# Head scores of the second layer from 32-row groups of one tile, in place of a block-diagonal copy

## The chip, the cores and the metric

The kernel runs on one core of a Trainium2 chip. The metric is the device time of one execution in microseconds (us). The core's engines run side by side and wait for each other through semaphores: PE (matrix products; PEld is its loading of the stationary operand), DVE (vector), ACT (activations), POOL (a second, slower elementwise engine) and SP, whose queue starts the transfers here.

## The reference

Eight batches of 128 tokens with 128 features pass through two layers. Layer 0 is a small attention over a context, a router over three experts and a gate. Layer 1 has 16 heads of 8 features each, first over the tokens and then over the context:

```python
q = q.reshape(B, N, NH, hd).transpose(0, 2, 1, 3)
attn_w = softmax(einsum('bhqd,bhkd->bhqk', q, k) * scale, axis=-1)
attn_out = einsum('bhqk,bhkd->bhqd', attn_w, v)
x = x + gate_a[:, None] * (attn_out.reshape(B, N, H) @ W_proj + b_proj)
q_c = _ln(x) @ W_qc + b_qc                 # then the same with k_c, v_c of the context
x = x + c_attn_out @ W_cproj + b_cproj
x = x + gate_m[:, None] * (gelu(x_norm2 @ W_mlp1 + b_mlp1) @ W_mlp2 + b_mlp2)
```

## The kernel before

**Order.** The program is written by hand, engine by engine. One list of steps (START, then ITEM for each of 16 items with SIDE_WORK put between its steps, then END) gives every engine its order; an engine takes the steps that it has a part in. An item is one batch of one of the two attentions of layer 1: items 0 to 7 the tokens, items 8 to 15 the context. A step such as `("scores", 1, 0)` is PE's part for the next item (ahead by 1), chunk 0; `("scores_out", 1, 0)` is what DVE does with it.

**Slots.** The queries and keys of layer 1 stand in a tile `slots`, split into a high and a low half so that the products keep their precision in the one-pass format F32R. In it the 128 rows are four groups of 32: row group j holds, for one head, 4 slots of 8 features, and the free dimension holds four columns of heads (c) and 128 tokens. So head (c, j) is 32 rows of column c.

**Scores.** For each item PE makes the scores twice. `scores_` (L593) makes them with queries as rows, four chunks of 128x512 in three banks in turn; DVE takes each row's maximum from a chunk (L911), `guard` (L920, L921) writes the 16 maxima as a high and a low half, PE turns them (L601), DVE copies the result to `guard_t` (L928). `probs1_` (L614) makes the scores with keys as rows, and four products with `head_sel` (L617) add the maxima to the same bank, so that ACT can take the exponent at once (L1103, L1106); POOL forms the low half (L1192). `mix_` (L633, L634) multiplies with the values, 32 small products, and DVE divides (L940 to L944).

**The block diagonal.** A chunk takes four heads in one product over all 128 rows. For this the moving operand is `diag`, which holds the slots of four heads side by side, zero outside each head's 32 rows. POOL zeroes it once (`anchor_`, L1163), and SP's queue copies the slots of each item into its diagonal blocks, four transfers an item and four more at each half (L1239, L1246). There are two of these buffers in turn, so SP waits for `scores_made` and `scores_t_made` of earlier items, and PE waits for the transfers at chunk 0 of each item.

**Start.** POOL also makes `pair_sel` from the identity (L1147), and ACT spreads it into `head_sel` (L998). DVE's step `norm` (L765) writes `hat`, the normalised tokens, from the reciprocal deviation that POOL makes (L1159); PE turns `hat` (L374).

## Time and profile before

| what | value |
|---|---|
| median of 2 runs | 239.12 us (238.36 to 239.89) |
| the profiled execution, its own time | 239.51 us |
| its span, first to last instruction | 237.7 us |
| PE busy | 197.0 us (83%) |
| DVE busy | 165.7 us (70%) |
| ACT busy | 137.5 us (58%) |
| POOL busy | 107.5 us (45%) |

The profiled execution is 0.39 us longer than the median, and its time is 1.8 us more than its span. PE's busy time counts the modelled tail of each product, so that 83% is more than the array's use. The 16 items lie between 79.8 and 216.7 us.

### The profile page before, as it was taken

To read this page: it belongs to the slowest core of one execution; us is meant where nothing else is said; L and a number is where in the kernel's file an instruction comes from. 1 tells how busy PE (TensorE), PEld (TensorE's weight loads), DVE (VectorE), ACT (ScalarE), POOL (GpSimd) and SP (SyncE) were. 2 spreads that over 40 slices of the span, in tenths; PEclk is the share of its full clock that TensorE was granted. 3 is DMA by queue.
4 is the path that set the end of the run, shared out by engine and by line. 5 is a ranking of instruction groups with operands and counts; after the bars stand their busy time and mean duration, and the time that the engine had idled before them with its cause. 6 is when DMAs were issued, how large, how long until landed. Compare 5 with 4: busy or idle time off the path is not lost.

```text
span 237.7 us, 4248 instructions
## 1 busy us (share of the span) xinstructions
PE 197.0 (83%) x1457; PEld 126.9 (53%) x1457; DVE 165.7 (70%) x389; ACT 137.5 (58%) x290; POOL 107.5 (45%) x111
## 2 busy tenths in 40 slices
PE   1709999998999899767878888889969888869995
PEld 0306865585445587535345554555635556555583
DVE  6892579096514598986459896889897798973432
ACT  5013528733576634654447766686648776768551
POOL 1690029133200054853037773578565487876200
PEclk9999999999999999977999999999999999979999
DMA  6970000000001531300045402044321344100002
GB/s 180 410 319 0 0 4 0 1 0 3 0 0 33 118 72 43 85 7 3 0 103 116 94 8 60 23 92 91 90 57 32 90 91 91 44 4 0 3 0 88
DMA packets 7269, 14.59 MB, mean 61 GB/s; under 512 B 1488, under 2 KB 1872, under 8 KB 7120
## 3 DMA queue, kind: packets, MB, share of 16 engines
q1 hardware_dynamic: 7248, 14.32, 21.8%
q8 instruction: 12, 0.20, 0.3%
q14 instruction: 9, 0.07, 0.1%
HBM read 5.40 MB, written 0.52 MB: 25 GB/s over the span
## 4 chain that ended last, share of the span: by engine, by line
PE 46%; DVE 35%; issue 9%; DMA 4%; ACT 2%; SPq 1%; POOL 1%; DVEq 0%; ACTq 0%
DVE hat L765 8%; DVE guard L911 8%; PE banks L374 5%; PE banks L449 4%; PE banks L450 4%; PE banks L558 3%; PE banks L593 3%; PE banks L684 3%; PE banks L675 3%; DVE bn L751 3%; DMA res<-in_x_dram 2%; PE banks L550 2%; PE banks L514 2%; DVE guard_pair L920 2%; PE banks L614 2%
## 5 line engine op out<-in xcount | busy, mean ns | idle before, releaser
L1192 POOL TENSOR_TENSOR arena<-arena 128x512 f16<-128x512 f32 x64 | 73.4, 1167 | 37.7 <-ACT arena L1106 37.7
L1103 ACT ACTIVATE arena<-banks 128x512 f32<-128x512 f32 x64 | 38.7, 604 | 24.3 <-PE banks L617 24.1
L911 DVE TENSOR_REDUCE guard<-banks 128x4 f32<-128x512 f32 x64 | 41.2, 683 | 8.1 <-PE banks L593 7.7
L1106 ACT ACTIVATE arena<-banks 128x512 f16<-128x512 f32 x64 | 38.7, 604 | 0.0
L614 PE MATMUL banks<-diag,slots 128*128 128x512 f32 x64 | 30.5, 476 | 2.7 <-issue 1.9
L593 PE MATMUL banks<-diag,slots 128*128 128x512 f32 x64 | 29.1, 490 | 2.6 <-DVE res L870 0.8
L617 PE MATMUL banks<-guard_t,head_sel 128*128 128x128 bf16 x256 | 26.7, 229 | 0.0
L617 PEld LDWEIGHTS banks<-guard_t,head_sel 128*128 128x128 bf16 x256 | 15.3, 102 | 15.0 <-issue 13.0
L1184 POOL CAST vals<-vrest 128x512 bf16<-128x512 f32 x4 | 2.8, 707 | 43.6 <-DVE vrest L903 43.6
L765 DVE TENSOR_SCALAR hat<-res,moments,rstd 128x128 f32<-128x128 f32 x32 | 19.5, 870 | 3.5 <-POOL rstd L1159 3.5
L1092 ACT CAST slots<-banks 128x512 fp32r<-128x512 f32 x24 | 13.5, 592 | 12.4 <-PE banks L560 12.1
L1038 ACT ACTIVATE arena<-banks,abias 128x128 f32<-128x128 f32 x56 | 15.7, 376 | 5.1 <-PE banks L450 4.8
L1157 POOL TENSOR_SCALAR var_eps<-moments 128x4 f32<-128x4 f32 (+1 forms) x11 | 2.5, 231 | 34.8 <-DVE moments L754 34.5
L558 PE MATMUL banks<-high,slot_sel 128*128 128x512 f32 x32 | 14.6, 457 | 4.2 <-DVE low L881 1.4
L614 PEld LDWEIGHTS banks<-diag,slots 128*128 128x128 f32 x64 | 12.8, 200 | 7.7 <-issue 4.4
L374 PE MATMUL banks<-ident,hat 128*128 128x128 f32 x40 | 7.9, 326 | 10.5 <-DVE hat L765 10.5
L633 PE MATMUL banks<-vals,arena 128*128 128x25 bf16 x256 | 15.0, 174 | 0.3 <-issue 0.3
L633 PEld LDWEIGHTS banks<-vals,arena 128*128 128x128 f16 x256 | 14.1, 96 | 1.6 <-issue 1.6
L634 PE MATMUL banks<-vals,arena 128*128 128x25 bf16 x256 | 15.0, 174 | 0.0
L593 PEld LDWEIGHTS banks<-diag,slots 128*128 128x128 f32 x64 | 11.4, 193 | 5.6 <-issue 1.5
L634 PEld LDWEIGHTS banks<-vals,arena 128*128 128x128 f16 x256 | 13.8, 96 | 0.0
L374 PEld LDWEIGHTS banks<-ident,hat 128*128 128x128 f32 x40 | 5.6, 167 | 14.7 <-DVE hat L765 13.7
(146 smaller groups left out, 393.8 us busy)
## 6 DMA issues: line engine op xcount, KB each, us to landing
diag<-slots SPq DMA_DIRECT2D x48, 128.0 KB, 2.4
diag<-slots SPq DMA_DIRECT2D x32, 64.0 KB, 2.0
hidden_sb<-in_hidden_w_dram SPq DMA_DIRECT2D x1, 1348.5 KB, 8.5
layer_sb<-in_layer_dram SPq DMA_DIRECT2D x1, 768.0 KB, 10.7
late_sb<-in_late_dram SPq DMA_DIRECT2D x1, 640.0 KB, 11.9
res<-in_x_dram SPq DMA_DIRECT2D x2, 256.0 KB, 4.3
arena<-in_ctx_turned_dram SPq DMA_DIRECT2D x1, 512.0 KB, 5.6
ctx_tok<-in_ctx_dram SPq DMA_DIRECT2D x1, 512.0 KB, 9.3
```

Of the source, the lines that this page charges most:

```text
L374: last = pe.transpose(o[:, j * P:(j + 1) * P], src[:, b0 + j, :], ident[:, :])
L558: pe.matmul(o, slot_sel[:, k, c].rearrange("p j s d -> p (j s d)"), high[:, n % 2, :], start=True, stop=False)
L593: pe.matmul(o, slots_q[:, b, c, :], diag[:, (i - 1) % NR, 1, :, c, :], start=True, stop=True).then_inc(S["scores_made"], 1)
L614: pe.matmul(o, slots_k[:, b, c, :], diag[:, i % NR, 0, :, c, :], start=True, stop=False)
L617: last = pe.matmul(o[:, j * P:(j + 1) * P], head_sel[:, c * HC + j, :], guard_t[:, i % 2, :], start=False, stop=(j == HC - 1))
L633: pe.matmul(at, ph[:, i % 2, c, j * P:(j + 1) * P], vals[:, a, b, h, :], start=True, stop=False)
L634: last = pe.matmul(at, pl[:, i % 2, c, j * P:(j + 1) * P], vals[:, a, b, h, :], start=False, stop=True)
L765: last = dve.tensor_scalar(hat[:, k % 2, j, :], t[:, b0 + j, :], moments[:, n, j, 0:1], rstd[:, n, j:j + 1], ALU.subtract, ALU.mult)
L911: dve.tensor_reduce(guard[:, i % 2, c * HC:(c + 1) * HC], by_batch(bank(("scores", i, c))), AX_X, ALU.max, negate=True).then_inc(S["scores ...
L1103: act.activation(pf[:, n % PR, :], bank(("probs1", i, c)), ACT.Exp, scale=SCALE1)
L1106: act.activation(ph[:, i % 2, c, :], bank(("probs1", i, c)), ACT.Exp, scale=SCALE1)\
L1192: pool.tensor_tensor(pl[:, i % 2, c, :], pf[:, n % PR, :], ph[:, i % 2, c, :], ALU.subtract)\
```

## The change

`diag`, its zeroing and all its transfers go, with their semaphores. The scores are made straight from `slots`: a product takes one head's 32 rows as stationary operand and the same 32 rows as moving operand, 128 columns, so a chunk of 512 columns is four products in place of one. A chunk is now one row group j with its four columns c (before it was one column with its four groups), and `head_sel`, `guard_pair` and `guard_t` are laid out by row group to match. `scores_` makes two chunks at a time, alternating between their two row groups and writing to two banks; it claims both banks first. `probs1_` makes a chunk from one row group: four products of scores, then four with `head_sel`. `pair_sel` is made by two reductions on DVE in place of a sum on POOL.

```diff
-        diag = sb("diag", [P, NR, 2, HC, NC, P], F32R)
-        pair_sel = sb("pair_sel", [P, NH])
-        head_sel = sb("head_sel", [P, NH, P], BF16)
+        pair_sel = sb("pair_sel", [P, NC])
+        head_sel = sb("head_sel", [P, NC, P], BF16)
+        pair_part = sb("pair_part", [P, NC, HC])
...
-                bank = [0, 1, 2][(i * NC + c) % 3]
-                o = claim(("scores", i, c), "scores_read", i * NC + c + 1, [bank])
-                pe.matmul(o, slots_q[:, b, c, :], diag[:, (i - 1) % NR, 1, :, c, :],
-                          start=True, stop=True).then_inc(S["scores_made"], 1)
+                if j % 2 == 0:
+                    pair = [claim(("scores", i, j + u), "scores_read", i * NC + j + u + 1, [(i * NC + j + u) % 3])
+                            for u in range(2)]
+                    for c in range(NC):
+                        for u in range(2):
+                            at = rows_of(j + u)
+                            last = pe.matmul(pair[u][:, c * P:(c + 1) * P], slots_q[at, b, c, :], slots_k[at, b, c, :],
+                                             start=(c == 0), stop=(c == NC - 1))
+                            if c == NC - 1:
+                                last.then_inc(S["scores_made"], 1)
...
-                    pe.wait_ge(diag_in[i % NR], 16 * HC * (i // NR + 1))
...
-                pe.matmul(o, slots_k[:, b, c, :], diag[:, i % NR, 0, :, c, :],
-                          start=True, stop=False)
                 for j in range(HC):
-                    last = pe.matmul(o[:, j * P:(j + 1) * P], head_sel[:, c * HC + j, :], guard_t[:, i % 2, :],
+                    pe.matmul(o[:, j * P:(j + 1) * P], slots_k[at, b, j, :], slots_q[at, b, j, :],
+                              start=(j == 0), stop=False)
+                for j in range(HC):
+                    last = pe.matmul(o[:, j * P:(j + 1) * P], head_sel[at, j, :], guard_t[at, i % 2, :],
                                      start=False, stop=(j == HC - 1))
...
+            rows = ident[:, :].rearrange("p (j y s c) -> p y c j s", j=HC, y=4, s=2, c=NC)[:, 0]
+            link(dve.tensor_reduce(pair_part[:], rows, AX_X, ALU.add))
+            dve.tensor_reduce(pair_sel[:], pair_part[:], AX_X, ALU.add).then_inc(S["pair_sel_made"], 1)
...
-                link(dve.tensor_copy(guard_pair[:, i % 2, 0:NH], guard[:, i % 2, :]))
-                dve.tensor_tensor(guard_pair[:, i % 2, NH:2 * NH], guard[:, i % 2, :], guard_pair[:, i % 2, 0:NH],
-                                  ALU.subtract).then_inc(S["guard_ready"], 1)
+                g = guard[:, i % 2, :].rearrange("p (j c) -> p j c", c=NC)
+                t = guard_pair[:, i % 2, :].rearrange("p (j x) -> p j x", j=HC)
+                link(dve.tensor_copy(t[:, :, 0:NC], g))
+                dve.tensor_tensor(t[:, :, NC:2 * NC], g, t[:, :, 0:NC], ALU.subtract).then_inc(S["guard_ready"], 1)
...
-            def anchor_(_):
-                pool.memset(diag[:].rearrange("p r s j c n -> p (r s j c n)").bitcast(F32), 0.0)\
-                    .then_inc(S["diag_zero"], 1)
...
-                    for j in range(HC):
-                        at = slice(j * 4 * D, (j + 1) * 4 * D)
...
-                        sp.dma_start(to.bitcast(F32), src.bitcast(F32)).then_inc(diag_in[n % NR], 16)
```

POOL's queue at the start, before the change: the two makings of `rstd` for the tokens, the zeroing of `diag`, then the first of the context.

```order
L1157 TENSOR_SCALAR var_eps<-moments 128x4
L1159 TENSOR_TENSOR rstd<-var_eps,power 128x4
L1163 MEMSET diag 128x8192
L1157 TENSOR_SCALAR var_eps<-moments 128x4
L1159 TENSOR_TENSOR rstd<-var_eps,power 128x4
```

POOL's queue at the same place after the change:

```order
L1159 TENSOR_SCALAR var_eps<-moments 128x4
L1161 TENSOR_TENSOR rstd<-var_eps,power 128x4
L1159 TENSOR_SCALAR var_eps<-moments 128x4
L1161 TENSOR_TENSOR rstd<-var_eps,power 128x4
L1167 CAST row_parts<-rows 128x512
```

The zeroing is gone, and what stood behind it has moved up; nothing took its place.

PE's queue in an item without side work (item 3 and the next item's scores), before the change: the turning of the maxima (L601), two chunks of scores (L593), then chunks of `probs1_` (L614 with its four L617) and of scores in turn.

```order
L601 MATMUL banks<-ident_h,guard_pair 128x128
L593 MATMUL banks<-diag,slots 128x512 x2
L614 MATMUL banks<-diag,slots 128x512
L617 MATMUL banks<-guard_t,head_sel 128x128 x4
L593 MATMUL banks<-diag,slots 128x512
L614 MATMUL banks<-diag,slots 128x512
L617 MATMUL banks<-guard_t,head_sel 128x128 x4
L593 MATMUL banks<-diag,slots 128x512
```

PE's queue at the same place after the change, where the turning is L602, the scores are L592 and `probs1_` is L615 and L618:

```order
L602 MATMUL banks<-ident_h,guard_pair 128x128
L592 MATMUL banks<-slots 128x128 x8
L615 MATMUL banks<-slots 128x128 x4
L618 MATMUL banks<-guard_t,head_sel 128x128 x4
L592 MATMUL banks<-slots 128x128 x8
L615 MATMUL banks<-slots 128x128 x4
L618 MATMUL banks<-guard_t,head_sel 128x128 x4
```

A chunk of 512 columns has become four products of 128, and the fourth chunk of scores has moved ahead of the second chunk of `probs1_`, to stand with the third.

## Rows read from the trace of the kernel before

**Rows 1.** The timeline's columns (start, us, engine, line, operation, idle before), all engines, the start.

```profile
2.58 0.43 SPq L1210 DMA_DIRECT2D hidden_sb<-in_hidden_w_dram  x1
...
7.36 3.75 PE L412 MATMUL banks<-arena,kq_w 128*128 128x512 f32 x4 [2.53 <-DMA arena<-in_ctx_turned_dram]
7.90 0.87 DVE L751 BATCH_NORM_STATS2 bn<-res 128x6 f32<-128x128 f32 x4 [1.04 <-DMA res<-in_x_dram]
9.10 1.08 DVE L765 TENSOR_SCALAR hat<-res,moments,rstd 128x128 f32<-128x128 f32 x4
10.57 6.93 POOL L1163 MEMSET diag<- 128x8192 f32 x1
10.77 7.39 DVE L765 TENSOR_SCALAR hat<-res,moments,rstd 128x128 f32<-128x128 f32 x4
18.21 1.11 PE L374 MATMUL banks<-ident,hat 128*128 128x128 f32 x4 [6.24 <-DVE hat L765]
```

**Rows 2.** The chain that ended last, in order of time: start, us, what.

```profile
19.32 1.71 PE banks L470 x2
...
22.74 3.03 PE banks L470 x6
...
26.66 1.24 PE banks L393 x12
...
42.30 0.86 PE banks L480 x2
...
48.95 1.34 PE banks L514 x12
```

**Rows 3.** DMA issues on the page: out<-in, queue, KB, us to landing.

```profile
hidden_sb<-in_hidden_w_dram SPq DMA_DIRECT2D x1, 1348.5 KB, 8.5
```

**Rows 4.** The waits by who waited for whom: us in total, times, longest.

```profile
PE banks L593 <- DMA diag<-slots: 0.7, 1, 0.7
```

**Rows 5.** Busy us (count) in stretches: PE, PEld, DVE, ACT, POOL, granted clock, DMA.

```profile
12.00:18.20 6.20, 0.00 (x0) 0.00 (x0) 6.15 (x4) 0.78 (x1) 5.50 (x1) 1.00 0.73 298
127.20:132.90 5.70, 4.65 (x57) 3.04 (x57) 5.53 (x11) 4.15 (x9) 4.57 (x5) 1.00 0.41 93
```

**Rows 6.** PE's timeline in an item without side work.

```profile
127.23 0.23 PE L601 MATMUL banks<-ident_h,guard_pair 128*128 128x128 bf16 x1 [0.28 <-DVE guard_pair L921]
...
128.65 0.47 PE L614 MATMUL banks<-diag,slots 128*128 128x512 f32 x1 [0.61 <-issue]
...
129.17 0.48 PE L593 MATMUL banks<-diag,slots 128*128 128x512 f32 x1
129.48 0.40 PE L614 MATMUL banks<-diag,slots 128*128 128x512 f32 x1
129.72 0.40 PE L617 MATMUL banks<-guard_t,head_sel 128*128 128x128 bf16 x4
129.93 0.47 PE L593 MATMUL banks<-diag,slots 128*128 128x512 f32 x1
...
132.92 0.23 PE L601 MATMUL banks<-ident_h,guard_pair 128*128 128x128 bf16 x1 [0.29 <-DVE guard_pair L921]
```

**Rows 7.** DVE's timeline in the same item.

```profile
128.47 2.66 DVE L911 TENSOR_REDUCE guard<-banks 128x4 f32<-128x512 f32 x4
131.16 0.58 DVE L920 CAST guard_pair<-guard 128x16 bf16<-128x16 f32 x1
131.78 1.08 DVE L921 TENSOR_TENSOR guard_pair<-guard,guard_pair 128x16 bf16<-128x16 f32 x1
```

**Rows 8.** The chain that ended last, its shares by line within 79.8 to 216.7 us.

```profile
by line: DVE guard L911 14.0%; issue 13.9%; PE banks L593 5.2%; PE banks L374 5.0%; PE banks L558 4.2%; DVE hat L765 3.9%; DVE guard_pair L920 3.9%; PE banks L614 3.9%; PE banks L617 3.5%; DVE guard_pair L921 3.0%; DMA diag<-slots 2.7%; PE 
```

**Rows 9.** PE's timeline around the only products with few rows (3*128).

```profile
47.32 1.02 PE L502 MATMUL banks<-arena,second_sb 128*128 128x512 f32 x2
48.28 0.41 PE L495 MATMUL banks<-ident,arena 3*128 3x3 f32 x4
48.62 0.34 PE L511 MATMUL banks<-row_parts,share 128*128 128x384 bf16 x1
```

More of the change, by code:

```diff
@@ L307, in pixart_block @@
             "p_high", "attn_t_ready", "mlp1_ready")}
-        diag_in = [sem(f"diag_in{r}") for r in range(NR)]
-        diag_k_in = sem("diag_k_in")
         def col(name, j=0):
@@ L575, in values_, with rows_of, scores_ @@
                 last.then_inc(S["values_made"], 1)
[L577 to L579 removed]
+            def rows_of(j):
+                return slice(j * 4 * D, (j + 1) * 4 * D)
+            def scores_(i, j):
+                if (i, j) == (0, 0):
                     side.extend([6, 7])
                 b = i % NB
[L582 to L595 removed]
+                if j == 0 and i % HB == 0:
+                    n = HEADS.index((("q", "qc")[i // NB], b // HB))
+                    pe.wait_ge(S["slots_first"], n + 1)
+                    pe.wait_ge(S["slots_rest"], 3 * n + 3)
+                if j % 2 == 0:
[8 more added lines that the diff above has]
+                                last.then_inc(S["scores_made"], 1)
+                if (i, j) == (NI - 1, NC - 1):
                     side.extend([0, 1, 2])
@@ L604, in probs1_ @@
             def probs1_(i, c):
-                b = i % NB
+                b, at = i % NB, rows_of(c)
                 if c == 0:
-                    pe.wait_ge(diag_in[i % NR], 16 * HC * (i // NR + 1))
                     pe.wait_ge(S["guard_t_ready"], i + 1)
@@ L630, in mix_ @@
                 for h in range(NH):
-                    c, j = divmod(h, HC)
+                    j, c = divmod(h, HC)
                     at = o[:, h * VW:(h + 1) * VW]
@@ L997, in _ @@
             act.wait_ge(S["pair_sel_made"], 1)
-            act.copy(head_sel[:], pair_sel[:, :].unsqueeze(2).to_broadcast([P, NH, P])).then_inc(S["head_sel_ready"], 1)
+            act.copy(head_sel[:], pair_sel[:, :].unsqueeze(2).to_broadcast([P, NC, P])).then_inc(S["head_sel_ready"], 1)
             def hat_(n):
@@ L1145, in _ @@
                                pattern=[[-1, P]], channel_multiplier=1).then_inc(S["ident_made"], 1)
-            pool.wait_ge(S["ident_made"], 1)
-            pool.tensor_tensor(pair_sel[:], ident[:, 0:NH], ident[:, NH:2 * NH], ALU.add)\
-                .then_inc(S["pair_sel_made"], 1)
             link(pool.memset(power[:], -0.5))
@@ L1210, in _ @@
                 sp.dma_start(tile, src).then_inc(S[name], 16)
-            sp.wait_ge(S["diag_zero"], 1)
-            by_slot = slots[:].rearrange("p b s c n -> p (b s) c n")
-            def made(kind, i):
-                n = HEADS.index((kind if i < NB else kind + "c", i % NB // HB))
-                sp.wait_ge(S["slots_first"], n + 1)
-                sp.wait_ge(S["slots_rest"], 3 * n + 3)
-            for n in range(-1, NI):
-                b = n % NB
-                alone = (n + 1) % HB == 0
-                if n >= 0:
-                    made("q", n)
-                    if n >= NR:
-                        sp.wait_ge(S["scores_t_made"], NC * (n - NR + 1))
-                    if not alone:
-                        made("k", n + 1)
-                        if n >= 1:
-                            sp.wait_ge(S["scores_made"], NC * n)
-                    for j in range(HC):
-                        at = slice(j * 4 * D, (j + 1) * 4 * D)
-                        if alone:
-                            to, src = diag[at, n % NR, 0, j], by_slot[at, 2 * b + 1]
-                        else:
-                            to, src = diag[at, n % NR, :, j], by_slot[at, 2 * b + 1:2 * b + 3]
-                        sp.dma_start(to.bitcast(F32), src.bitcast(F32)).then_inc(diag_in[n % NR], 16)
-                if alone and n + 1 < NI:
-                    made("k", n + 1)
-                    if n >= 1:
-                        sp.wait_ge(S["scores_made"], NC * n)
-                    for j in range(HC):
-                        at = slice(j * 4 * D, (j + 1) * 4 * D)
-                        sp.dma_start(diag[at, n % NR, 1, j].bitcast(F32), slots_k[at, (n + 1) % NB].bitcast(F32))\
-                            .then_inc(diag_k_in, 16)
             for g, (b0, nb, _) in enumerate(MLPS):
```

17 lines of the change are left out of this document (2 added, 15 removed).

## The prediction

> **What bounds the kernel now.** I read the busy shares first, then the chain that ended last, then the timeline at the places that the change touches. No engine bounds the whole span; three stretches matter here.
>
> The start. PE does nothing at all between 12.0 and 18.2 us [rows 5], and the row that ends this idle time names DVE's `hat`, 6.24 us [rows 1]. Four such operations took 1.08 us at 9.10, but the next four took 7.39, and they end just after POOL's zeroing of `diag` (10.57 plus 6.93 is 17.50). The same four instructions on the same shapes are held as long as the zeroing runs.
>
> The items without side work. From one turning of the maxima to the next it is 5.69 us (127.23 to 132.92) [rows 6]. DVE is busy for 5.53 of 5.70 us there, PE for 4.65 [rows 5]; DVE's operations stand end to end: four maxima in 2.66, then 0.58 and 1.08 for the halves [rows 7]. So DVE sets the pace and PE has about 1.05 us to spare. Six of the sixteen gaps are of this kind.
>
> The items with side work, between 79.8 and 216.7 us as a whole. The chain runs through many engines in turn. PE's scores hold 5.2% of these 136.9 us (7.1 us), the score product of `probs1_` 3.9% (5.3 us), its `head_sel` products 3.5% (4.8 us) [rows 8].
>
> **The start: a gain.** Without the zeroing, `norm` of the second half has nothing to wait behind and ends at about 10.8 + 1.1 = 11.9, when PE has just ended its first four transposes. That is 6.2 us from a wait on the path. What is next late: PE's next products need the weights in `hidden_sb`, issued at 2.58 and landed 8.5 later, at about 11.1 [rows 1, 3], so they are there.
>
> A second gain may follow it. PE's 512-column instructions stand 0.855 us apart at 19.3 and 0.43 at 42.3, and of the six at 22.74 about one is still slow (3.03 against 6 x 0.43 = 2.58) [rows 2]. These are the paces of 1.2 and 2.4 GHz; the granted clock reads 1.00 already [rows 5], so I go by the spacing. The slow pace lasts from 18.2 to about 23.6, behind an idle stretch; before the idle stretch PE was already at work from 7.36 [rows 1]. If it doesn't pause, the fast pace can come earlier in the work. It is worth 0 to 5.4 / 2 = 2.7 us; I take 1.5, since nothing but PE stands on most of that path.
>
> The two new reductions on DVE are small; at most they take what the blocked small ones take, 0.58 each [rows 7]. What hides them is DVE's own wait of 1.04 us for the second half of x [rows 1]; without that cover they would push `norm` by at most 1.2 us. `head_sel` waits for them but is first read in item 0, some 75 us later. The sum on POOL that they replace stood beside all this: 0.
>
> **The transfers: little.** All 80 go from SP's queue, which then holds only the loads and the results; nothing is moved past anything there. PE waited once for them, 0.7 us, at the first context item [rows 4]. Those transfers cost the chain a larger share (2.7% is 3.7 us [rows 8]), but beside them DVE's mix and copy had to run anyway. I take 0.5, between 0 and 0.7. That PE's chunk 0 now waits for the slots alone is the same wait one transfer earlier.
>
> **The products: a cost.** A chunk of 512 columns is now four products, each with its own load of the stationary operand. No row shows an F32R product of 128 columns on 32 rows. Bounds from the nearest rows:
> - From below: four bf16 products of 128 columns take 0.21, 0.052 each (129.72 to 129.93); an F32R chunk of 512 columns takes 0.24 when its load is hidden (129.48 to 129.72), a quarter of which is 0.06 [rows 6].
> - From above: six plain 32-bit products of 128 columns (twelve instructions) take 1.34 [rows 2], 0.223 each.
> - Between: instructions with only 8 columns stand 1.24 / 12 = 0.103 apart [rows 2]. What remains there is the load of 128 four-byte columns.
>
> I take 0.103 for `probs1_`, where four products in a row use the same 32 rows: the loads can't be hidden behind columns that take half as long. A chunk there becomes 0.41 + 0.21 against 0.24 + 0.21, 0.17 more. The chain holds 5.3 us of these at some 0.31 each, 17 chunks: 2.9 us.
>
> For the scores the two row groups alternate, so that the load of one may lie beside the columns of the other. I take the middle of 0.052 and 0.103, 0.078: a chunk is 0.31, as now when its load shows (129.17 to 129.48 [rows 6]), so 0. But the first chunk of a pair ends only with the second, so where the chain goes from the first chunk straight to DVE's maxima, about five places, the other chunk's 0.31 is added; and the fourth chunk now stands ahead of side work that it stood behind. Together 2.0 us. The pair claims both banks first; the second one needs the maxima of two chunks before, which ran 0.67 us each (2.66 / 4 [rows 7]) while PE made a chunk of `probs1_` (now 0.62): level, 0.
>
> PE now also changes between products on 32 rows and on 128 rows, four times an item by its order (into the scores, out for the mix, in again, out for the turning). The only products with few rows in the trace are four transposes between 48.18 (47.32 plus two instructions of 0.43) and 48.62 [rows 9]: 0.44 us for two changes, of which four loads can explain up to 0.41. So one change costs 0.02 to 0.22; I take 0.1, and count 20 on the chain: 2.0 us.
>
> The Trainium skill, TensorEngine Tiling (Array Packing), section Tiling Modes, says that a change of the tiling mode drains the engine. The rows agree in so far as L495 starts 0.10 after L502's last column; by that rule a change would cost the tail that the trace gives a product, 1.02 - 0.86 = 0.16, and the sum below would be 1.2 us higher.
>
> In the six gaps that DVE bounds, PE gets 4 x 0.17 + 4 x 0.1 = 1.08 us more, where 1.05 is free. PE and DVE come out level, so I add nothing; at any higher price PE takes over there. The halves of the maxima (L920, L921) write the same 16 numbers in groups of four: 0.
>
> **Sum.** Against the profiled execution's own 239.5: -6.2 -1.5 -0.5 +2.9 +2.0 +2.0 = 238.2. That execution is 0.4 over the median, so 238 us. The gain at the start and the cost in the items cancel. With the ends of the unknown costs in the load-bound case alone: 232 to 244.
>
> **Rivals.**
> - *The loads hide* (231 us). Products on different row groups overlap fully, and loads run beside columns, so every product costs 0.052: a chunk of `probs1_` is 0.42 against 0.45 and a chunk of scores 0.21 against 0.31, on the chain 17 x 0.03 and 23 x 0.05 to 0.1 less, which pays for the late first chunk and half of the changes. 239.5 - 8.2 + 0.3 - 0.4 = 231. For it: with 512 columns F32R loads do hide (0.24 against 0.21). Against it: the 0.103 of the 8-column instructions, and that all eight products of a `probs1_` chunk use the same 32 rows. The Trainium skill, TensorE: Matmul & The Clock Gate, Part 3, states that products in different row groups run side by side, with 3.07 times the rate for four of them at 512 columns; no row here has two row groups in turn.
> - *F32R loses its pace at 128 columns* (265 us, the slower side). The one-pass format takes 0.24 for 512 columns where the plain one takes 0.86 [rows 2, 6]; if with few columns it falls to the plain format's 0.223, a chunk of `probs1_` is 0.65 longer and a chunk of scores 0.14 (two row groups side by side) to 0.58 longer. The chain alone then gives 17 x 0.65 + 23 x 0.14 to 0.58 + 4 = 18 to 28; with PE as the bound in every item 4 x 0.65 + 4 x 0.14 to 0.58 + 0.4 - 1.05 = 2.5 to 4.3, times 16, 40 to 68. I take 35: 239.5 - 8.2 + 35 = 266, about 265. It decides from about 0.10 a product on, where PE's load passes DVE's in the six gaps. For it: no row shows F32R below 512 columns. Against it: nothing in the rows ties the pace to the count of columns.
> - *The start gains nothing* (245 us). If `hat` or PE behind it is held by something else that the zeroing hides (a transfer, since the DMA share is 0.73 there [rows 5]), 6.2 + 1.5 are not won and the cost in the items remains: 239.5 - 0.5 + 6.9 - 0.4 = 245.5. Against it: the first four `hat` ran in 1.08 with the transfers under way.
>
> **How the numbers follow.** Load-bound as summed: 0.46. Loads hidden: 0.20. F32R slow: 0.29. Start gains nothing: 0.05. 2% of the median is 4.8 us, about what a measurement of this kernel can tell from no change, so faster is below 234.3 and slower above 243.9. The load-bound case gives 0.09, 0.31 and 0.06 of faster, same and slower; hidden loads 0.18 and 0.02; slow F32R 0.29 slower; the last 0.01 and 0.04. Sum: 0.27, 0.34, 0.39. The range for 8 in 10 runs from 229 (loads hidden and the whole second gain) to 265, the middle of the slow case; the likeliest case's own range is 232 to 244.
>
> **What would show it.** The start: `hat` of the second half at about 1.1 us for four, PE's 6.2 us wait gone. The products: spacing within a chunk of `probs1_` (L615): 0.10 is my case, 0.05 the first rival, 0.2 the second. The pairs (L592): eight in about 0.62. In the items without side work, a gap still near 5.7 us with DVE end to end; if it is 7 or more, PE has become the bound. At the borders of the mix, gaps of about 0.1. I am wrong if the spacing isn't near 0.10, or if the freed time at the start is taken by a transfer.

## The result, and the profile after

The changed kernel takes 274.64 us (median of 11 executions, 271.92 to 282.69) against 240.32 for the kernel before beside it (10 executions, 237.87 to 243.18): a ratio of 1.143, 95% interval 1.138 to 1.149. It is 34 us slower, outside the predicted range. The executions of a kernel fall into faster ones and slower ones (over 1.5% longer than the fastest, mostly at a lower granted clock), and from here on a time is the median of the faster ones, 274.40 us for the changed kernel, with the extremes of all. The execution whose profile is read here took 281.01 us, 6.6 more; shares and paces are read from it, not the total.

The page of the changed kernel: TensorE's busy tenths and its granted clock, in 40 slices.

```profile
PE   2999998999799977879999989999999999999995
PEclk9999999999959555885555985555555555555899
```

PE is now busy nearly throughout, and in more than half of the slices at 5 tenths, the level of 1.2 GHz. Before, the items ran at 2.4 for the most part (a mean of 0.96 over all 16).

The start of the changed kernel, in its timeline (start, us, engine, line, operation, idle before):

```profile
10.40 1.11 DVE L769 TENSOR_SCALAR hat<-res,moments,rstd 128x128 f32<-128x128 f32 x4
11.57 0.66 PE L371 MATMUL banks<-ident,hat 128*128 128x128 f32 x4 [0.57 <-DVE hat L769]
13.82 2.74 PE L467 MATMUL banks<-norm_t,hidden_sb 128*128 128x512 f32 x6
17.28 1.40 PE L390 MATMUL banks<-first_sb,hidden_sb 128*128 128x8 f32 x12
70.53 0.66 PE L592 MATMUL banks<-slots 32*128 32x128 f32 x8
```

The second `hat` takes 1.11 where it took 7.39 [rows 1]; PE's wait of 6.24 is 0.57; the 12 small products start at 17.28 where they stood at 26.66 [rows 2]. The gain at the start is there. It is lost later:

The changed kernel in stretches (length, then busy us and count of PE, PEld, DVE, ACT, POOL; granted clock): two items without side work, and all items.

```profile
122.15:128.84 6.69, 6.48 (x82) 5.79 (x82) 4.51 (x10) 3.25 (x6) 5.28 (x5) 0.65 0.01 2
172.64:180.40 7.76, 7.75 (x82) 6.94 (x82) 5.76 (x11) 4.34 (x8) 4.62 (x4) 0.50 0.01 3
74.50:255.00 180.50, 173.25 (x1426) 136.78 (x1426) 106.36 (x237) 89.05 (x166) 80.08 (x74) 0.58 0.01 1
```

An item of 5.70 us at clock 1.00, with PE busy for 4.65 [rows 5], is now 7.76 at 0.50, with PE busy for 7.75: PE has become the bound, at half its pace. What its products take at either level is in PE's timeline:

```profile
122.39 0.66 PE L592 MATMUL banks<-slots 32*128 32x128 f32 x8
122.86 0.60 PE L615 MATMUL banks<-slots 32*128 32x128 f32 x4
123.31 0.39 PE L618 MATMUL banks<-guard_t,head_sel 32*128 32x128 bf16 x4
...
172.85 1.11 PE L592 MATMUL banks<-slots 32*128 32x128 f32 x8
173.77 1.05 PE L615 MATMUL banks<-slots 32*128 32x128 f32 x4
174.62 0.43 PE L618 MATMUL banks<-guard_t,head_sel 32*128 32x128 bf16 x2
```

From start to start: at full clock eight score products take 0.47 (0.059 each) and four of `probs1_` 0.45 (0.11 each); at half clock 0.92 and 0.85 (0.115 and 0.21).

### The profile page after: what moved, and what is told of

The parts are those of the page before. It is cut to its first block, busy times and chain, and to the rows that moved or that the text cites. A ratio compares the mean times of both kernels' runs of the same rounds, so it can differ in the third digit from the quotient of the medians.

```text
span 279.2 us, 4909 instructions
## 1 busy us (share of the span) xinstructions
PE 259.6 (93%) x1841; PEld 190.3 (68%) x1841; DVE 157.9 (57%) x391; ACT 139.2 (50%) x290; POOL 100.7 (36%) x109
## 4 chain that ended last, share of the span: by engine, by line
PE 82%; DVE 11%; issue 3%; ACT 1%; POOL 1%; DVEq 0%; POOLq 0%
PE banks L615 16%; PE banks L592 9%; PE banks L618 8%; PE banks L371 6%; PE banks L511 5%; PE banks L547 4%; PE banks L555 4%; DVE hat L769 4%; PE banks L446 3%; PE banks L447 3%; PE banks L676 3%; PE banks L557 3%; PE banks L634 3%; PE banks L685 2%; PE banks L635 2%
## 5 line engine op out<-in xcount | busy, mean ns | idle before, releaser
L615 PE MATMUL banks<-slots 32*128 32x128 f32 x256 | 64.9, 401 | 0.3 <-ACT arena L1111 0.2
L615 PEld LDWEIGHTS banks<-slots 32*128 32x128 f32 x256 | 55.4, 299 | 11.3 <-issue 8.4
L618 PE MATMUL banks<-guard_t,head_sel 32*128 32x128 bf16 x256 | 39.0, 299 | 0.0
L592 PE MATMUL banks<-slots 32*128 32x128 f32 x256 | 32.0, 389 | 1.3 <-DVE guard L915 1.2
L592 PEld LDWEIGHTS banks<-slots 32*128 32x128 f32 x256 | 26.7, 284 | 8.2 <-issue 5.2
L618 PEld LDWEIGHTS banks<-guard_t,head_sel 32*128 32x128 bf16 x256 | 23.0, 137 | 0.0
L555 PE MATMUL banks<-high,slot_sel 128*128 128x512 f32 x32 | 18.0, 561 | 2.2 <-DVE slots L896 0.8
L634 PEld LDWEIGHTS banks<-vals,arena 128*128 128x128 f16 x256 | 14.5, 103 | 3.5 <-issue 3.3
L634 PE MATMUL banks<-vals,arena 128*128 128x25 bf16 x256 | 16.0, 183 | 0.0
L635 PE MATMUL banks<-vals,arena 128*128 128x25 bf16 x256 | 15.7, 181 | 0.0
L557 PE MATMUL banks<-low,slot_sel 128*128 128x512 f32 x32 | 15.3, 479 | 0.0
L635 PEld LDWEIGHTS banks<-vals,arena 128*128 128x128 f16 x256 | 14.6, 104 | 0.4 <-issue 0.3
L769 DVE TENSOR_SCALAR hat<-res,moments,rstd 128x128 f32<-128x128 f32 x32 | 12.6, 456 | 3.7 <-POOL rstd L1161 3.7
L511 PEld LDWEIGHTS banks<-second_sb,arena 128*128 128x128 f32 x96 | 14.4, 227 | 0.1
```

What stands on the lines that cost most here:

```text
L511: last = pe.matmul(o[:, e * P:(e + 1) * P], tok(hidden[:, 2 * e + r, :], b % HB), ew2[:, e, r, :], start=False, stop=(e == E - 1 and r == 1))
L555: pe.matmul(o, slot_sel[:, k, c].rearrange("p j s d -> p (j s d)"), high[:, n % 2, :], start=True, stop=False)
L592: last = pe.matmul(pair[u][:, c * P:(c + 1) * P], slots_q[at, b, c, :], slots_k[at, b, c, :], start=(c == 0), stop=(c == NC - 1))
L615: pe.matmul(o[:, j * P:(j + 1) * P], slots_k[at, b, j, :], slots_q[at, b, j, :], start=(j == 0), stop=False)
L618: last = pe.matmul(o[:, j * P:(j + 1) * P], head_sel[at, j, :], guard_t[at, i % 2, :], start=False, stop=(j == HC - 1))
L634: pe.matmul(at, ph[:, i % 2, c, j * P:(j + 1) * P], vals[:, a, b, h, :], start=True, stop=False)
```

## The experiments

"Clock over the items" is the mean granted one over all 16 items of the profiled execution, whose time stands behind it. It differs from one execution to the next, so runs are compared by the next column: the granted clock of whole executions, the parts ahead of and behind the items included, of the same ones as the median in the last column. "Rows" and "columns" are those of the score products of `scores_` and `probs1_`; "selector" is the row count of the `head_sel` products; "added" are thrown-away products of 128 rows and 512 columns. In e4, e5 and e10 the scores are not each head's own.

| Run | scores_ | probs1_ | selector | added | clock over the items | clock of the whole | us |
|---|---|---|---|---|---|---|---|
| e1 | 128 x 512 | 128 x 512 | 128 | 0 | 0.96 (230.57 us) | 0.970 to 0.978 | 232.45 (230.57 to 232.66) |
| e12 | 128 x 512 | 128 x 512 | 32 | 0 | 0.75 (251.44 us) | 0.935 | 238.98 (238.98 to 251.44) |
| e2 | 128 x 128 | 128 x 128 | 128 | 0 | 0.82 (270.1 us) | 0.895 | 263.08 (263.08 to 270.1) |
| e4 | 128 x 128 | 128 x 128 | 128 | 0 | 0.89 (259.32 us) | 0.875 to 0.927 | 259.32 (256.97 to 261.27) |
| e6 | 32 x 128 | 128 x 512 | 128 | 0 | 0.82 (244.95 us) | 0.907 to 0.921 | 238.13 (236.88 to 244.95) |
| e14 | 32 x 128 | 128 x 512 | 128 | 32 | 0.93 (235.35 us) | 0.942 to 0.956 | 236.62 (234.71 to 243.5) |
| e15 | 32 x 128 | 128 x 512 | 128 | 64 | 0.98 (233.1 us) | 0.983 to 0.984 | 233.08 (232.61 to 233.61) |
| e7 | 128 x 512 | 32 x 128 | 32 | 0 | 0.62 (289.06 us) | 0.739 to 0.748 | 288.01 (286.42 to 289.66) |
| e5 | 32 x 512 | 32 x 512 | 32 | 0 | 0.65 (256.55 us) | 0.753 to 0.772 | 257.03 (255.27 to 258.04) |
| after | 32 x 128 | 32 x 128 | 32 | 0 | 0.58 (281.01 us) | 0.749 to 0.760 | 274.40 (271.92 to 282.69) |
| e9 | 32 x 128 | 32 x 128 | 128 | 0 | 0.67 (273.28 us) | 0.780 to 0.785 | 272.69 (272.09 to 289.5) |
| e10 | 64 x 128 | 64 x 128 | 32 | 0 | 0.57 (299.54 us) | 0.720 to 0.725 | 294.06 (293.65 to 299.94) |
| e8 | 32 x 128 | 32 x 128 | 32 | 64 | 0.61 (309.81 us) | 0.727 to 0.745 | 308.82 (304.62 to 309.81) |
| e16 | 32 x 128 | 32 x 128 | 32 | 128 | 0.62 (328.93 us) | 0.786 | 312.64 (312.64 to 333.52) |
| e17 | 32 x 128 | 32 x 128 | 32 | 192 | 0.83 (303.58 us) | 0.940 | 285.49 (285.49 to 305.56) |

The times of e2, e12, e16 and e17 rest on one execution each; e3, e11, e13 and e18 stand in the text.

### First: the start, and what short products cost

**e1**, the kernel before with the zeroing of `diag` moved behind `split`:

```diff
-            def anchor_(_):
-                pool.memset(diag..., 0.0).then_inc(S["diag_zero"], 1)
+                # the same memset at the end of split_
```

> The kernel before, with POOL's zeroing of the diagonal buffer moved from the start to behind the step split, where DVE has nothing to do for 5 us. If the zeroing held DVE's hat at the start and the slow pace of PE behind it, hat of the second half takes 1.1 us instead of 7.4, the scores of item 0 start 8 to 9 us earlier, and the time is 231 to 233 us. Rival: what is won at the start is lost before the end (a transfer of the slots or the zeroing at its new place comes late): 236 to 240 us.

232.45 us against 238.70 beside it, ratio 0.973 (0.967 to 0.978): the wait behind the zeroing was worth 6.3 us, without any change of the products. This run, not the kernel before, is what the new products have to be held against: they cost 274.40 - 232.45 = 42.0 us.

**e3**, the changed kernel with an unused buffer of the same size zeroed at the old place:

```diff
+            def anchor_(_):
+                pool.memset(diag..., 0.0).then_inc(S["diag_zero"], 1)
```

> The changed kernel with the zeroing of a buffer of the old size put back at its old place; nothing reads the buffer. If the start's gain is whole in the changed kernel, this is 8 to 9 us longer than it, 282 to 284 us, with hat of the second half at 7.4 us again. Rival: the items set their own pace by the clock and the gain is not seen in the time: within 2 us of 274.6.

282.97 us (280.24 to 292.66), 8.6 more than the changed kernel. The start's gain is whole inside the change.

**e2**, the kernel before, its score products cut into four of 128 columns on all 128 rows:

```diff
-  pe.matmul(o, slots_k[:, b, c, :], diag[:, i % NR, 0, :, c, :], ...)
+  for j in range(HC):
+      pe.matmul(o[:, j * P:(j + 1) * P], slots_k[:, b, c, :], diag[:, i % NR, 0, j, c, :], ...)
```

> The kernel before, with each score product of 512 columns made as four of 128 columns, each with its own load, still on 128 rows and from the diagonal buffer; nothing else changes. Theory one, the 32 rows lower the granted clock: here it stays at 0.95 or more, the products stand about 0.10 us apart, and the time is 242 to 252 us. Theory two, many short products with loads of their own lower the clock, whatever their rows: the clock in the items reads 0.5 and the time is 270 us or more. Theory three, F32R loses its pace at 128 columns: the products stand 0.2 us apart at clock 1.0, 265 us or more.

263.08 us in its fastest execution; none of the three theories. Two neighbouring items of this run:

```profile
124.10:130.81 6.71, 5.78 (x81) 5.49 (x82) 5.22 (x8) 4.13 (x8) 5.26 (x5) 1.00 0.34 78
130.81:140.53 9.72, 9.29 (x81) 9.13 (x82) 6.32 (x13) 3.47 (x7) 4.30 (x4) 0.54 0.25 56
```

The same 81 products take 6.7 us at full clock and 9.7 at half. So two things cost: the short products themselves, and the clock, which falls in some items on 128 rows too.

**e4**, the changed kernel's products on all 128 rows straight from the slots, without copy or zeroing:

```diff
-  pe.matmul(o[...], slots_k[at, b, j, :], slots_q[at, b, j, :], ...)
+  pe.matmul(o[...], slots_k[:, b, c, :], slots_q[:, b, c, :], ...)
```

> The split kernel without the diagonal buffer, its zeroing and its transfers: the same four products of 128 columns a chunk take all 128 rows of the slots for both operands, so a score is the sum over the four heads of a column (the heads are not kept apart; the rest of the computation runs on these scores). It has the changed kernel's count of products and loads and its start, without the 32 rows. Theory one: granted clock 0.95 or more, 234 to 245 us. Theory two: clock 0.5 in the items, 262 us or more.

259.32 us, clock 0.89 over the items: between the two theories. As many products as the changed kernel, and 15 us less: with full rows the clock mostly holds, with 32 it doesn't. But the short products cost 26.9 us against e1 on full rows too. At clock 1.00 an item takes 7.39, with neither PE (5.83) nor DVE (6.60) busy throughout: a product takes 0.11 to 0.12 there, and the two engines wait for each other in turn (PE 0.91 and 0.65, DVE 0.25 and 0.44).

### Second: rows against columns, and the two halves

**e5**, wide products on 32 rows:

```diff
-  pe.matmul(o[...], slots_k[at, b, j, :], slots_q[at, b, j, :], ...)   # four
+  pe.matmul(o, slots_k[at, b, 0, :], slots_q[at, b, :, :], ...)        # one
```

> The changed kernel with its score products wide again: one product of 32 rows and 512 columns a chunk, the queries or keys of the first column against all four, so that the scores of the other three columns are not theirs (that part of the computation is changed); the head_sel products stay as four of 128 columns on 32 rows. It is the cell of 32 rows and 512 columns beside the kernel with zeroing later (128 rows, 512 columns, 232.5 us), the one with 128 full rows and 128 columns (259.8) and the changed kernel (32 rows, 128 columns, 274.6). If few rows lower the granted clock, whatever the columns: items at 0.5 to 0.7 as in the changed kernel, and 255 to 275 us. If it is the many short products with a load each: the score products keep their old pace, 64 chunks pay 0.2 us more each for the head_sel products (four at 0.11 in place of one), so 232 + 13 = 245 us, with the granted clock above 0.9 over the items.

257.03 us, as the theory of rows has it. With e1, e4 and the changed kernel this closes a square. The clock of the whole is about 0.97 (wide) and 0.90 (short) on 128 rows, 0.76 and 0.75 on 32: the rows of all three kinds of product move it by 0.15 to 0.21, the columns by 0.01 to 0.07. The time doesn't split that way: rows cost 24.6 us on wide and 15.1 on short products, columns 26.9 on 128 rows and 17.4 on 32.

**e6**, **e7**: e1 with `scores_` alone, or `probs1_` alone, from 32-row groups (the edits are those of the change, one function each).

> The kernel with zeroing later, and of the change only the scores_ products (four of 128 columns on 32 rows each in place of one of 512 on 128); probs1_ keeps its block-diagonal copy. At full clock the changed kernel's 8 score products took 0.47 us, 0.235 a chunk where the wide product of before takes about 0.3, so that nothing is lost in the items at full clock: 230 to 236 us if the clock stays above 0.95. If any 32-row products lower the granted clock: these are a quarter of an item's products, and items fall to half pace in part, 242 to 258 us.

> The other half alone: probs1_ from 32-row groups (score and head_sel products), scores_ with its block-diagonal copy, zeroing later. The chunk's eight products at 0.11 each take 0.9 us at full clock where two wide ones take about 0.6: 64 chunks at 0.3 are 19 us of TensorE, of which the loop guard, probs1, scores, maxima carries a part, 240 to 252 us with the clock above 0.95. If few rows or short products lower the clock here too: 255 to 270 us. Theory one (loss in the clock from both halves alike) has this run and the one with scores alone each lose about half of 42 us; theory two (loss from probs1 alone, whose products share one row group and so wait for each other's loads) has this one near 270 and the other near 232.

238.13 and 288.01 us: +5.7 and +55.6 against e1; e7 is above every size that its text names. Of the two theories in these texts the second is the nearer, that the loss comes from `probs1_`; but the halves add up to 61, not 42, so they don't simply add. Two items of e6 without side work show what the first half costs:

```profile
162.00:169.45 7.45, 7.45 (x69) 5.50 (x67) 4.76 (x12) 4.24 (x9) 4.59 (x4) 0.52 0.15 36
196.54:201.31 4.77, 4.59 (x73) 3.53 (x69) 4.30 (x12) 4.14 (x9) 4.61 (x5) 1.00 0.24 62
```

At full clock the item is shorter than any of the kernel before, 4.77 against 5.68; at half clock it is 7.45. The 32-row scores are a gain that the clock takes away.

**e8**, the changed kernel with a thrown-away full-row product ahead of each `probs1_` chunk:

```diff
+  pe.matmul(o, ident_h[:, :], head_sel[...512 columns...], start=True, stop=True)
```

> The changed kernel with one product more ahead of each probs1 chunk: 128 rows, 512 columns, bf16, into the same PSUM tile, overwritten by what follows, so that its work is thrown away. 64 such products at 0.22 us (full clock) to 0.43 us (half) add 14 to 27 us of TensorE. If the granted clock falls because most of an item's products leave the greater part of the array's rows unused, these wide ones raise it, and the time comes to 255 to 275 us although work was added. If the clock doesn't answer to them: 288 to 302 us.

308.82 us, above both expected sizes, and no higher a clock: against the theory of few rows, as it stood. One such product beside so many narrow ones doesn't bring the clock back.

### Third: rows alone

**e9** (changed kernel, selectors on 128 rows) and **e12** (e1, selectors on 32 rows) change only the rows of the selectors, and with them how often PE goes from products on 32 rows to products on 128 and back:

```diff
-  head_sel[at, j, :], guard_t[at, i % 2, :]                    # e9
+  head_sel[:, c * NC + j, :], guard_t[:, i % 2, :]
-  head_sel[:, c * HC + j, :], guard_t[:, i % 2, :]             # e12
+  head_sel[0:32, c * HC + j, :], guard_t[0:32, i % 2, :]
```

> The changed kernel, with only its 256 head_sel products on all 128 rows again (16 selectors, zero outside their head, in place of four on 32 rows): as many products, of the same columns, and at 1.2 GHz of the same time (four took 0.65 us in the kernel with 32-row scores, where they have 128 rows, and 0.65 us in the changed one). Theory one: TensorE's granted clock falls because most of its products use a quarter of the rows. Then more rows in a third of an item's products raise it: a mean over the items above the 0.58 of the changed kernel, to 0.62 to 0.85, and 245 to 270 us. Theory two: it falls for the many short products with a load each, whatever their rows: 0.58 and 272 to 278 us.

> The kernel with zeroing later, 128-row score products and block-diagonal copy as before; only its 256 head_sel products use 32 rows in place of 128 (all 32 rows that aren't zero lie in the first group, so nothing is left out). Rows are the only thing changed: as many products, the same columns, the same loads. Rows theory: the granted clock over the items falls below the 0.96 of that kernel, to 0.75 to 0.93, and the time to 235 to 250 us. Short-products theory: 0.96, 231 to 234 us. A gain is not excluded, if a load of 32 rows is cheaper: 229 to 231 us.

e12: even its fastest execution (238.98 us) is 6 us above e1's slowest, at a clock of the whole of 0.935 against 0.970 to 0.978; the others take up to 251.44. Two items without side work of the longest:

```profile
122.69:130.31 7.62, 7.62 (x58) 4.25 (x57) 5.33 (x11) 4.33 (x9) 4.61 (x4) 0.50 0.31 70
154.75:160.65 5.90, 5.04 (x58) 3.10 (x58) 5.24 (x11) 4.77 (x10) 4.55 (x4) 1.00 0.41 93
```

At 1.00 the narrow selectors add 0.06 us to the item (5.90; the same item of e1 took 5.84). At 0.50 PE is busy for all of 7.62 us. e9: the clock is a little higher (0.780 to 0.785 against 0.749 to 0.760), in the direction of the theory of rows, but its four executions scatter from 272.09 to 289.5 us, and the time is the same. An item at 0.50 takes 8.16 there, not 7.76: in the changed kernel's trace selectors mingle with the next pair of scores (from 174.62 on), in e9's they stand apart.

**e10**, score products on 64 rows:

```diff
-  at = rows_of(j + u)
+  at = slice(j % 2 * 64, j % 2 * 64 + 64)
```

> The changed kernel with its 512 score products on 64 rows in place of 32 (the sums over two heads, so that the scores are not each head's own: that part of the computation is changed); all else as it was. Rows theory: a clock between the 0.58 of 32 rows and the 0.88 of the kernel with 128 full rows, so 0.62 to 0.80 over the items, and 250 to 272 us. Short-products theory: 0.58 and 272 to 278 us.

294.06 us, clock no higher than the changed kernel's; neither theory. The clock doesn't go by rows alone, step by step: 64 rows don't lift it off 0.50. An item is 9.22 there, not 7.76: with two groups in place of four, no product of `probs1_` stands among a pair of scores in its trace.

**e11**, three row groups in turn:

```diff
   for c in range(NC):
       for u in range(2): ...            # the pair of scores, two row groups
+      product(c)                        # one of probs1_, a third row group
```

> The changed kernel in another order on TensorE alone: the pair of score products of the next item waits for the probs1 chunk behind it, and the four score products of that chunk go between the pair's eight, on a third row group. In the changed kernel's trace at 1.2 GHz a score product alone in its row group took 0.215 us (its load of 128 columns and its stream of 128, one behind the other), one of two alternating groups 0.115, and where three groups happened to alternate, the three together 0.21. If a load runs beside the stream of another row group and only there: a pair and its chunk take 0.9 us in place of 1.8 at that clock, twice an item, 16 to 29 us less, so 246 to 259 us. If the order doesn't matter: 272 to 278 us. The clock should stay near 0.58 by either theory of the clock.

275.44 us (275.32 to 281.2): no gain. The mechanism is there, as its timeline shows at 1.2 GHz:

```profile
174.54 0.48 PE L603 MATMUL banks<-slots 32*128 32x128 f32 x2 [0.42 <-DVE guard L936]
174.54 0.47 PE L627 MATMUL banks<-slots 32*128 32x128 f32 x1
174.78 0.45 PE L603 MATMUL banks<-slots 32*128 32x128 f32 x2
174.82 0.41 PE L627 MATMUL banks<-slots 32*128 32x128 f32 x1
```

Three products take 0.22 to 0.24 us together, as much as one alone in its group. But PE's busy time in an item fell only from 7.75 to 6.78, as some trios had formed before by themselves, and PE now waits: the item takes 7.48.

### Fourth: does added work bring the clock back

**e14**, **e15**: e6 with a thrown-away product ahead of every second, or every, `probs1_` chunk (the line of e8).

> The kernel with 32-row scores alone (238.9 us, clock 0.82 over the items), and ahead of every second probs1 chunk one product more on 128 rows and 512 columns of bf16, overwritten by what follows. 32 such products are 7 us at 2.4 GHz and 14 at 1.2. Theory one (the clock follows how much of the array works): clock 0.9 to 0.96 over the items and 231 to 237 us. Theory two: clock 0.82 or below and 243 to 253 us.

> The same with one such product ahead of every probs1 chunk: 64 products, 14 us at 2.4 GHz and 28 at 1.2. At full clock TensorE then has 5.5 us of work an item where items took 4.8 to 5.2. Theory one: clock 0.94 to 0.97 and 232 to 239 us. Theory two: clock 0.82 or below and 250 to 265 us.

236.62 and 233.08 us, clocks 0.93 and 0.98, as theory one has it. e15 is 5 us faster than e6 though it does 64 more products, and its executions lie within 1 us of each other. It is no faster than e1. One of its items, and all of them:

```profile
153.45:158.61 5.16, 5.07 (x74) 3.65 (x73) 4.16 (x11) 4.24 (x9) 4.62 (x5) 1.00 0.22 56
75.52:214.11 138.59, 123.65 (x1341) 83.85 (x1342) 102.49 (x245) 91.00 (x171) 83.15 (x78) 0.98 0.11 28
```

**e16**, **e17**: the changed kernel with two and three such products a chunk.

> The changed kernel with two products of 128 rows and 512 columns (bf16, overwritten by what follows) ahead of every probs1 chunk, 128 in all, where one a chunk left the clock at 0.61 and took 309 us. If the clock is the whole loss and two are enough to bring it back: the items then have some 4 us of the kernel's own work and 1.7 us of added work at 2.4 GHz, 5.5 to 6.0 us, as long as those of the kernel with zeroing later: 234 to 246 us and a clock above 0.9. If two are not enough, each adds 0.43 us and more at 1.2 GHz: 64 more are 28 to 35 us, 335 to 345 us.

> The same with three a chunk, 192 in all. If they bring the clock back: 6.4 to 7.0 us an item without side work, 245 to 262 us, below the changed kernel's 274.6 though a fifth of all its TensorE work is thrown away. If not: 360 to 380 us.

312.64 and 285.49 us: the 64 products that e17 has more make it faster, its slowest execution (305.56) by 7 us than e16's fastest. Both expected sizes missed, as the clock came back only in some items. The two kinds of item stand side by side, in e17:

```profile
139.34:153.48 14.14, 13.81 (x94) 8.76 (x95) 4.98 (x10) 4.33 (x9) 4.61 (x4) 0.50 0.01 2
246.35:254.51 8.16, 7.93 (x93) 5.47 (x96) 5.26 (x11) 4.35 (x9) 4.63 (x4) 1.00 0.00 1
```

and in e16:

```profile
139.32:151.76 12.44, 12.22 (x90) 8.16 (x91) 4.99 (x10) 4.34 (x9) 4.61 (x4) 0.50 0.01 2
243.67:251.01 7.34, 7.27 (x90) 5.12 (x93) 5.18 (x11) 4.40 (x9) 4.62 (x4) 1.00 0.01 2
```

At full clock four more thrown-away products an item cost 8.16 - 7.34 = 0.82, 0.2 each; without the eight of e16 the changed kernel's item would take 7.34 - 1.64 = 5.7 us at full clock, an estimate. That is as long as e1's (5.69).

**e13**, e1 without VectorE's subtraction (**e18**, e15 without it):

```diff
-  dve.tensor_tensor(guard_pair[...], guard[...], guard_pair[...], ALU.subtract)
```

> The kernel with zeroing later, without VectorE's subtraction that makes the low half of the maxima (it leaves out that half: the shift of the exponents is then the maximum rounded to bf16, which the normalisation takes out again). VectorE bounds the items without side work there at 5.7 us, of which the subtraction takes 1.08 beside GpSimd's product. Theory one: VectorE's waiting for GpSimd is what made items 5.7 and not 4.8 us. Then 8 to 14 items lose 0.6 to 1.1 us each: 219 to 227 us, if the clock stays above 0.95. Rival: the copy ahead of it takes the wait over (from 0.54 to 1.1 us or more), or the loop from the transposed maxima over TensorE is late next: 230 to 234 us.

> The kernel with 32-row scores and one thrown-away product a chunk (233.1 us), without VectorE's subtraction of the low half of the maxima (left out as in the run without it). At 1.00 its items are bound by TensorE (5.1 of 5.2 us busy), and the subtraction takes 0.17 us there, so it gives little: 231 to 233 us. If the loop over the maxima is what ends last in them, 0.2 to 0.4 us an item: 226 to 230 us.

e13: 230.25 us, ratio 0.961 (0.956 to 0.967) to the kernel before, the fastest of all. It gives about 2.2 us against e1, not 6 or more, since, as its rival has it, the wait moves on: the multiplication at the item's end (L942, two operands in SBUF) takes 1.29 in its item at 151.05, where e1's took 0.62. e18: 237.72 us at clock 0.91, 4.6 more than e15 and outside both expected sizes; the clock no longer held throughout.

## Why the prediction was wrong, point by point

**What bounds the kernel before: right.** e1 takes the wait out of the start and gains what a wait on the path gives. In the items DVE's chain stands end to end as read, but taking 1.08 us out of it gave only about 2.2 in all (e13).

**The start: right.** Predicted 6.2 + 1.5 = 7.7; measured 6.3 (e1) and 8.6 (e3). The fast pace did come earlier: six products take 2.74 at 13.82. What the transfers (0.5) are worth by themselves was not tried.

**The price of a product: right for `probs1_`, and at 2.4 GHz alone.** 0.103 for `probs1_`, measured 0.11; 0.078 for `scores_`, measured 0.059, nearer to the 0.052 of the first rival. At 1.2 GHz they take 0.21 and 0.115.

**The change of shape (0.1 each): right in size. The late first chunk (2.0): not isolated.** PE's timeline at full clock, in e12 (selectors on 32 rows):

```profile
155.27 0.39 PE L614 MATMUL banks<-diag,slots 128*128 128x512 f32 x1
155.59 0.39 PE L617 MATMUL banks<-guard_t,head_sel 32*128 32x128 bf16 x4
155.92 0.50 PE L593 MATMUL banks<-diag,slots 128*128 128x512 f32 x1
```

and in the same item of e1 (on 128):

```profile
146.50 0.40 PE L614 MATMUL banks<-diag,slots 128*128 128x512 f32 x1
146.74 0.40 PE L617 MATMUL banks<-guard_t,head_sel 128*128 128x128 bf16 x4
146.94 0.47 PE L593 MATMUL banks<-diag,slots 128*128 128x512 f32 x1
```

From start to start it is 0.32 and 0.33 in e12, 0.24 and 0.20 in e1: 0.21 for the two changes. The Trainium skill, TensorEngine Tiling (Array Packing), section Tiling Modes, says that a change of the tiling mode drains the engine; the trace agrees, with these 0.1 us a change. The item as a whole hides them, as PE is not its bound at full clock. e6 has the pairs, and its items at full clock got shorter, but they changed in more than the late first chunk.

**"PE and DVE come out level, so I add nothing": the step that failed.** PE's side of that sum was 4.65 + 1.08 us at 2.4 GHz, and the granted clock of 1.00 in the items of before was carried over to the products of after, unasked. The item came out at 7.76 with PE alone as the bound. The terms of products and transfers, +6.9 less 0.5, were to cost 6.4 us and cost 42.0. By an estimate the clock makes most of it: seven items of e17's profile ran at 1.00 throughout, as the same seven did in e1. They take 70.95 us; less their 84 added products at 0.205, if each delays its item by that, it is 53.7, against 50.7 in e1, so 0.4 an item, where 42.0 is 2.6 an item. The trace of before held the warning that the prediction left out. Its own stretches, early in the item with the most side work:

```profile
99.00:102.00 3.00, 1.27 (x7) 0.60 (x6) 2.81 (x6) 0.14 (x1) 1.55 (x2) 1.00 0.37 93
102.00:105.00 3.00, 3.00 (x13) 1.94 (x14) 2.06 (x10) 1.30 (x3) 1.74 (x3) 0.50 0.00 0
105.00:108.00 3.00, 0.89 (x6) 0.23 (x4) 3.00 (x4) 1.96 (x4) 2.75 (x3) 0.93 0.00 0
```

The clock does fall here, behind a stretch in which PE was busy for 1.27 of 3.00 us, and comes back; a rival in which narrower products bring it down or keep it from coming back was not among the three.

**The rivals.** *Loads hide*: half right as a mechanism, without the gain: right for `scores_`, where two row groups alternate, wrong for `probs1_`, where one is used. The Trainium skill, TensorE: Matmul & The Clock Gate, Part 3, has products of different row groups run side by side; the trace agrees, as two of them at 2.4 GHz take 0.118 together and three at 1.2 GHz 0.22 (e11), about as long as one alone in its group (0.11 and 0.21). *F32R loses its pace* gave 265, the nearest number, by a mechanism that is not there: at 2.4 GHz the pace is 0.059 to 0.11, half of its 0.223 or less. That 0.21 was measured at 1.2 GHz is the clock. *The start gains nothing*: refuted by e1 and e3.

**What lowers the clock, and what stays open.** Shown: fewer rows in the same 256 selectors lower it (e12), and runs on 32 rows stand lower than runs on 128, on wide products and on short ones (the square); work added on full rows brings it back where only the scores are narrow (e15), and added work can shorten the kernel (e15 against e6, e17 against e16). Items of the same steps run at either level in one execution, and at the lower one PE is busy with hardly a gap. The changed kernel's own stretches show what stood ahead of a fall:

```profile
83.00:90.00 7.00, 7.00 (x69) 6.30 (x68) 4.67 (x12) 2.64 (x6) 1.54 (x2) 0.99 0.00 0
90.00:93.00 3.00, 3.00 (x50) 2.80 (x51) 1.64 (x4) 2.04 (x6) 2.20 (x3) 0.51 0.03 5
164.90:260.00 95.10, 95.02 (x775) 76.46 (x776) 53.67 (x120) 50.40 (x92) 45.91 (x43) 0.50 0.01 1
```

and its timeline what stood ahead of a rise:

```profile
109.57 3.78 PE L547 MATMUL banks<-norm_t,layer_sb 128*128 128x512 f32 x4
113.30 0.76 PE L555 MATMUL banks<-high,slot_sel 128*128 128x512 f32 x1
113.86 0.43 PE L557 MATMUL banks<-low,slot_sel 128*128 128x512 f32 x1
```

At 90 the clock falls while PE is busy, amid an item's products on 32 rows. It comes back four times in the items and just behind them (shortly after 83, at 113.9, 154.9 and 260.7), each time in a run of products on all 128 rows that none on 32 rows breaks. Between 164.9 and 260 products on 32 rows break the runs on 128 again and again, and the clock stays at 0.50 for 95 us; the longest of these runs, from 206.77 to 211.65 with 32 products of 25 columns in it, doesn't bring it back either, and why stays open. The Trainium skill, TensorE: Matmul & The Clock Gate, Part 1, ties the slow clock to idleness of TensorE; here PE is busy for 95.02 of those 95.10 us, the trace doesn't agree, and the measurement decides.

e12 alone can't tell few rows from the many changes between 32 and 128 rows that come with them. But the count of changes doesn't order the runs: e9 has eight an item where the changed kernel has four, at no lower a clock, and e15 as many as e6, at a higher one. Open: why 64 rows (e10) and one added product a chunk (e8) didn't help, and how the narrow products share in the loss, as the halves (e6, e7) don't add up. Not tried: the changed kernel with its clock held without added work.

## What to carry to other kernels

Products on fewer rows of the array can cost nothing by themselves, or even shorten an item at full clock (e6), and still halve TensorE's clock for everything around them: read the granted clock of the stretch, price PE's work at both levels, and ask which engine is the bound at the lower one. Take a change apart before it is judged: the gain here (2.7%) came from an operation on POOL that had only to be moved, and it needs none of the new products. When PE is near its limit, the test for a clock problem is cheap: add thrown-away full-row work and see whether the time falls. If it doesn't, the clock isn't cleared: in e8 and e16 the time rose, and the clock was still the loss.

## What the runs showed of the hardware that was not expected

- With PE busy all the time the clock can stay at 1.2 GHz: 164.9 to 260 us of the changed kernel, 95.02 of 95.10 us busy.
- e12 leaves out only rows of the selectors that are zero, and its clock is lower.
- 64 more products made a kernel 5 us faster (e15 against e6), and 64 others made one faster too (e17 against e16).
- A short F32R product alone in its row group takes load and columns one after the other: 0.11 us at 2.4 GHz, 0.21 at 1.2 (from 173.77 on PE's load rows start 0.11 behind a product, and the next product 0.11 behind the load). Another row group's product runs beside it at no cost (e11).
- DVE's subtraction of two SBUF operands over 16 columns takes 1.08 us beside POOL's product [rows 7] and 0.17 without it, in e6:

```profile
199.54 0.42 DVE L926 CAST guard_pair<-guard 128x16 bf16<-128x16 f32 x1
199.99 0.17 DVE L927 TENSOR_TENSOR guard_pair<-guard,guard_pair 128x16 bf16<-128x16 f32 x1
```

  The difference, 0.91, is what e6's item at full clock is shorter (5.68 to 4.77). The Trainium skill, SBUF — State Buffer, section SBUF: two separate sides, has DVE and GpSimd hold one pair of ports by turns for a whole instruction; the 1.08, the 0.17 and the wait that moved to the next such operation in e13 agree.
